# Dense graph-attention layers over two parts of the destination columns, with sums turned into columns for their reciprocals

## The chip, the cores and the metric

The kernel runs on one core of a Trainium2 chip. The metric is the device time of one execution in microseconds (us). The engines that matter here are PE (TensorE, matrix products and transposes), DVE (VectorE), ACT (ScalarE), POOL (GpSimd, which only issues scatters here) and SP (SyncE, which issues the plain transfers).

## The reference, cut to what matters

A graph of 3125 nodes and 100,000 edges goes through ten layers. Layers 4 to 9 of them are the six "dense" ones that the change touches: four layers with weights `W_std` followed by gelu, one with `W_skip`, and one of the second attention network. Each computes the following (the last one without the loops):

```python
h = x @ W; al = h @ a_src; ar = h @ a_dst
logit = leaky_relu(al[src] + ar[dst], 0.2)
m = segment_max(logit, dst)
e = exp(logit - m[dst]); z = segment_sum(e, dst)
out = segment_sum((e / z[dst])[:, None] * h[src], dst)   # + b, then gelu in the first four
```

## The kernel before, in words

The node count is padded to `NS` = 3200 = 25 blocks (`NB`) of 128 (`P`). A dense layer does not gather edges. For each block `b` of 128 source nodes it works on a 128 x 3200 matrix: 128 sources on the partitions, all destinations as columns. `edge_counts[b]` says how many edges join each pair, `absent[b]` (bf16) is a mask with a huge number where there is none. The six layers are numbered 0 to 5 here, in the order of the loop in `graph_networks`; layer 0 also makes the two tables from `totals`, layers 0 to 3 end with gelu on transposed data (`to_columns`), layers 4 and 5 hand over to `update_nodes`.

Everything is in `gat_layer`, L1407. Each engine has its own program, and only semaphores join them. DVE's program, in its order, sets the course of a layer:

1. Mask stage (L1597 to L1604, not in layer 0): one instruction over 128 x 3200 for each of the 25 blocks, which takes the minimum of `low` and (mask - al). Each waits for the one before it through `lowered`. SP loads the masks into six slots (L1461 to L1464).
2. Columns: PE transposes `low` in 25 tiles (L1496), DVE reduces seven chunks of up to 512 columns (`CHUNKS`, L1610) and makes `ucol` and `vcol` by five small operations. PE spreads both over the partitions (L1503, L1510), ACT copies `u` out of PSUM (L1548) and DVE copies `v` (L1624).
3. Weight loop (L1634 to L1645): for each block a `pair_up` (L1631: max(u + 0.8 al, v)), an exponential on ACT (L1551), and on DVE the weighting by the counts (L1644). `pair_up(b + 1)` stands ahead of the weighting of `b`. Then PE multiplies the weights with the node table, 7 chunks into 7 PSUM banks (L1518). There are three slots (`SLOTS`) for pairs and three for counts.
4. Tail: ACT copies the 65 x 3200 sums out (L1555). In layers 0 to 3 PE spreads row 64, the sum of weights, over 64 partitions (L1524), DVE takes the reciprocals of all 64 x 3200 of them (L1650) and multiplies (L1651), ACT applies gelu (L1559). In layers 4 and 5 PE transposes (L1529) and DVE copies (L1655).

POOL runs beside all of this: `Held.scatter` (L1394) issues indirect transfers, 23 for each batch, which sort edges for a later stage. Layer 0 has 10 batches, layers 1 to 4 have 5 each, layer 5 has 4 (`SHARES`, L1339). A layer is one `phase`, which ends with a barrier of all engines: the next layer begins only when POOL, too, is through with its share.

## Time and profile before

| | us |
|---|---|
| median of 3 runs | 9316.98 (9311.03 to 9320.52) |
| the profiled execution | 9331.5 |
| its span | 9329.7 |
| PE busy | 6574.4 (70%) |
| DVE busy | 7626.3 (82%) |
| ACT busy | 4875.6 (52%) |
| POOL busy | 6336.9 (68%) |

The profile covers one execution. Busy shares are means over stages that differ; the dense layers lie in the stretch from 5722.2 us, the first start of L1478, to 8013.4 us, and inside it each layer is read by its stages. A matmul of fp32 data appears as two instructions of PE, a transpose as one.

### The profile page before, as it was taken

To read this page: it belongs to the slowest core of one execution; us is meant where nothing else is said; L and a number is where in the kernel's file an instruction comes from. 1 tells how busy PE (TensorE), PEld (TensorE's weight loads), DVE (VectorE), ACT (ScalarE), POOL (GpSimd) and SP (SyncE) were. 2 spreads that over 40 slices of the span, in tenths; PEclk is the share of its full clock that TensorE was granted. 3 is DMA by queue.
4 is the path that set the end of the run, shared out by engine and by line. 5 is a ranking of instruction groups with operands and counts; after the bars stand their busy time and mean duration, and the time that the engine had idled before them with its cause. 6 is when DMAs were issued, how large, how long until landed. Compare 5 with 4: busy or idle time off the path is not lost. (4 is left out here: it accounts for less than half of the span.)

```text
span 9329.7 us, 168664 instructions
## 1 busy us (share of the span) xinstructions
PE 6574.4 (70%) x34746; PEld 4298.3 (46%) x34746; DVE 7626.3 (82%) x21823; ACT 4875.6 (52%) x10033; POOL 6336.9 (68%) x5363
## 2 busy tenths in 40 slices
PE   3776648888868888877888874264564464799996
PEld 2554425555444555545555553231221122477775
...
GB/s 110 26 25 26 25 64 166 165 165 164 159 104 156 168 165 167 166 117 142 180 182 182 180 145 162 254 239 165 194 195 188 188 156 209 95 69 69 68 70 41
DMA packets 1667479, 1285.30 MB, mean 138 GB/s; under 512 B 1400290, under 2 KB 1470002, under 8 KB 1642690
## 3 DMA queue, kind: packets, MB, share of 16 engines
...
q14 instruction: 127, 1.04, 0.0%
...
## 5 line engine op out<-in xcount | busy, mean ns | idle before, releaser
L1087 POOL DMA_INDIRECT got<-table_conv,rec x2880 | 2777.5, 964 | 1387.5 <-issue 1132.1
L1401 POOL DMA_INDIRECT edges_by_src<-held_meta,held_place x782 | 1799.3, 2301 | 526.7 <-DMA held_place<-held_slots 290.2
L1108 PE MATMUL ps_count<-hot_src,hot 128*128 128x500 f16 (+1 forms) x6720 | 1625.5, 373 | 360.2 <-DVE snap L1231 327.7
L1196 ACT ACTIVATE hot_src<-distance,ones 128x1500 f16<-128x1500 f32 (+1 forms) x720 | 1172.9, 1629 | 24.6
L329 POOL DMA_INDIRECT edges_by_dst<-send,slots x782 | 858.2, 1097 | 424.9 <-issue 237.8
L716 POOL DMA_INDIRECT got<-table_heads,rec x880 | 860.8, 978 | 327.6 <-issue 233.0
L1108 PEld LDWEIGHTS ps_count<-hot_src,hot 128*128 128x128 f16 x6720 | 638.7, 109 | 879.6 <-issue 549.2
L1518 PE MATMUL ps_dense<-dense_tiles,table_nodes 128*65 128x512 f32 (+1 forms) x2100 | 849.3, 557 | 252.2 <-DVE dense_tiles L1644 252.2
L1231 DVE TENSOR_TENSOR snap<-snap,ps_count 128x1000 f32<-128x1000 f32 (+1 forms) x720 | 910.7, 1265 | 113.6 <-DMA edge_totals<-snap 110.0
L1215 DVE TENSOR_SCALAR hot_src<-column,rec 128x1000 f16<-128x1000 f16 (+3 forms) x2160 | 1002.7, 470 | 0.0
L1189 ACT ACTIVATE distance<-column,rec 128x1000 f32<-128x1000 f16 (+1 forms) x720 | 847.3, 1177 | 0.0
L1154 PEld LDWEIGHTS ps_sum<-wval,hot 128*128 128x128 f32 x5760 | 736.1, 196 | 228.1 <-issue 211.2
L1154 PE MATMUL ps_sum<-wval,hot 128*128 128x66 f32 (+1 forms) x5760 | 780.4, 280 | 12.7 <-DVE wval L1279 6.1
L1551 ACT ACTIVATE dense_tiles<-dense_tiles,al 128x3200 f32<-128x3200 f32 x150 | 444.3, 2962 | 592.4 <-DVE dense_tiles L1631 592.4
L380 ACT ACTIVATE lo_t<-ps_lo 128x128 f32<-128x128 f32 x782 | 216.6, 277 | 900.9 <-PE ps_lo L359 900.9
L366 PE MATMUL ps_look<-taken,lo_t 128*128 128x25 f32 x1564 | 464.5, 385 | 282.9 <-issue 282.9
L1518 PEld LDWEIGHTS ps_dense<-dense_tiles,table_nodes 128*65 128x65 f32 x2100 | 280.8, 139 | 820.7 <-issue 610.4
L366 PEld LDWEIGHTS ps_look<-taken,lo_t 128*128 128x128 f32 x1564 | 392.1, 311 | 501.0 <-issue 500.6
L1169 ACT ACTIVATE turned<-ps_turn 128x256 f32<-128x256 f32 x720 | 276.1, 383 | 614.3 <-PE ps_turn L1135 609.7
L1119 PE MATMUL ps_top<-ident,top 128*128 128x128 f32 x1200 | 273.9, 294 | 405.6 <-DVE diff L1308 373.8
L1631 DVE SCALAR_TENSOR_TENSOR dense_tiles<-dense_tiles,al 128x3200 f32<-128x3200 f32 x150 | 530.8, 3542 | 7.6 <-PE ps_dense L1518 7.4
L1191 ACT ACTIVATE distance<-column,rec 128x500 f32<-128x500 f16 (+1 forms) x720 | 526.3, 731 | 0.0
...
## 6 DMA issues: line engine op xcount, KB each, us to landing
...
dense_tiles<-edge_counts SPq DMA_DIRECT2D x150, 1600.0 KB
...
```

The costliest lines, as they stand in the source:

```text
L329: pool.indirect_dma_start(records_dst, bass.IndirectOffsetOnAxis(ap=slots[0][0:part, at:at + 1], axis=0), send[0:part, n % 3, c, :], None) ...
L366: pe.matmul(ps_look[:, (c - 1) % 2, 0:NB], lo_t[:, (c - 1) % 2, :], taken[:, (c - 1) % 2, :], start=True, stop=True).then_inc(looked, 1)
L716: pool.indirect_dma_start(got[:, slot, t, :], None, table, bass.IndirectOffsetOnAxis(ap=rec[:, slot, t, 0:1].bitcast(I32), axis=0),).then_ ...
L1087: pool.indirect_dma_start(got[:, slot, t, :], None, table, bass.IndirectOffsetOnAxis(ap=rec[:, slot, t, 0:1].bitcast(I32), axis=0),).then_ ...
L1108: m = pe.matmul(ps_count[:, n, 0:size], hot16[:, sl, :], hot_src[:, sl % 2, t, at:at + size], start=t == 0, stop=t == G - 1)
L1154: m = pe.matmul(ps_sum[:, 0:VW], hot[:, sl, :], wval[:, sl % 2, t, :, :].rearrange("p h c -> p (h c)"), start=t == 0, stop=t == G - 1)
L1189: act.activation(distance[:, half:half + width], column[:, :], ACT.Square, scale=-1.0, bias=rec[:, sl, G - 1, 3:4]).then_inc(s["distance_r ...
L1196: act.activation(hot_src[:, sl % 2, G - 2:G, :].rearrange("p t s -> p (t s)")[:, width - half:2 * width], distance[:, :], ACT.Relu, scale= ...
L1215: return dve.tensor_scalar(hot_src[:, one % 2, t, 0:upto], column[:, 0:upto], rec[:, one, t, 3:4], None, ALU.is_equal)
L1231: dve.tensor_tensor(snap[:, three, :].rearrange("p (n c) -> p n c", n=banks), snap[:, (three - 1) % RING, :].rearrange("p (n c) -> p n c", ...
L1401: pool.indirect_dma_start(self.table, bass.IndirectOffsetOnAxis(ap=self.place[0:part, c:c + 1], axis=0), self.meta[0:part, c, :], None).th ...
L1518: m = pe.matmul(dn.ps[0:D + 1, c, 0:n], st.table[:, b, 0:D + 1], dn.pair[:, b % SLOTS, 512 * c:512 * c + n], start=b == 0, stop=b == NB - 1)
```

## The change

The 3200 destination columns are worked in two parts of 1536 and 1664 columns (`PARTS`). All steps over blocks run first for part 0 and then for part 1: 50 steps of half the width, `k` = 0 to 49, in place of 25. The mask stage has eight slots of half the width, the weight loop five (`SPACES`). `make_columns(0)` stands between mask steps 29 and 30, `make_columns(1)` behind the weighting of step 3; PE spreads part 1 behind its matmuls of step 5, and ACT, which now copies `v` as well as `u`, copies part 1 behind the exponential of step 7. When part 0 is summed, ACT copies it out behind the exponential of step 27.

In layers 0 to 3 the sums are no longer spread over 64 partitions before their reciprocals are taken. PE turns them into columns of 128 (a matmul with one moving column for each block, L1539 of the changed kernel), DVE takes the reciprocals of 128 x 12 or 128 x 13 numbers at once (L1688), PE spreads those over the partitions by transposes (L1545), and DVE multiplies straight from PSUM (L1692). For part 0 this is done inside the weight loop, on PE behind the matmuls of step 30 and on DVE behind the weighting of step 33.

```diff
--- before.py
+++ after.py
@@ -1339,6 +1339,13 @@
 SHARES = [range(0, 10), range(10, 15), range(15, 20), range(20, 25), range(25, 30), range(30, 34)]
 CHUNKS = [(c, min(512, NS - 512 * c)) for c in range(-(-NS // 512))]
 PROJ = [range(7 * k, min(7 * k + 7, NB)) for k in range(-(-NB // 7))]
+PARTS = [range(0, 3), range(3, len(CHUNKS))]
+PART_AT = [512 * part[0] for part in PARTS] + [NS]
+PART_BLOCKS = [range(at // P, end // P) for at, end in zip(PART_AT, PART_AT[1:])]
+WIDE = max(end - at for at, end in zip(PART_AT, PART_AT[1:]))
+SPACES = SLOTS * NS // WIDE
+MAXED_FIRST, TURN_AFTER, SPREAD_AFTER, COPY_AFTER = 5, 3, 5, 7
+OUT_AFTER, SUM_AFTER, SCALE_AFTER = NB + 2, NB + 5, NB + 8
...
-    MASKS = 2 * SLOTS
-    masks = [dn.pair[:, k // 2, (k % 2) * (NS // 2):(k % 2 + 1) * (NS // 2)].bitcast(mybir.dt.bfloat16) for k in range(MASKS)]
+    MASKS = 8
+    pair_flat, count_flat = (tiles.rearrange("p a c -> p (a c)") for tiles in (dn.pair, dn.count))
+    masks = [pair_flat[:, k * WIDE // 2:(k + 1) * WIDE // 2].bitcast(mybir.dt.bfloat16) for k in range(MASKS)]
+    steps = [(h, b) for h in range(2) for b in range(NB)]
+    cols = [slice(PART_AT[h], PART_AT[h + 1]) for h in range(2)]
+    size = [PART_AT[h + 1] - PART_AT[h] for h in range(2)]
+    all_low = [NB, NB] if totals is not None else [NB, 2 * NB]
+
+    def pair_of(k):
+        return pair_flat[:, (k % SPACES) * WIDE:(k % SPACES) * WIDE + size[k // NB]]
+
+    def count_of(k):
+        return count_flat[:, (k % SPACES) * WIDE:(k % SPACES) * WIDE + size[k // NB]]
...
         def v_bank(c):
-            return (7 + c) % 8
+            return 7 if c in (PARTS[0][0], PARTS[1][0]) else c - 1
...
-                for b in range(NB):
-                    if b >= MASKS:
-                        sp.wait_ge(lowered, b - MASKS + 1)
-                    sp.dma_start(masks[b % MASKS], absent[b]).then_inc(mask_in[b % MASKS], 16)
-            for b in range(NB):
-                if b >= SLOTS:
-                    sp.wait_ge(weighted, b - SLOTS + 1)
-                sp.dma_start(dn.count[:, b % SLOTS, :], edge_counts[b]).then_inc(count_in[b % SLOTS], 16)
+                for k, (h, b) in enumerate(steps):
+                    if k >= MASKS:
+                        sp.wait_ge(lowered, k - MASKS + 1)
+                    sp.dma_start(masks[k % MASKS][:, 0:size[h]], absent[b][:, cols[h]]).then_inc(mask_in[k % MASKS], 16)
+            for k, (h, b) in enumerate(steps):
+                if k >= SPACES:
+                    sp.wait_ge(weighted, k - SPACES + 1)
+                sp.dma_start(count_of(k), edge_counts[b][:, cols[h]]).then_inc(count_in[k % SPACES], 16)
...
+            def spread_logits(h):
+                pe.wait_ge(columns_ready, 2 * (h + 1))
+                for c in PARTS[h]:
+                    if c > PARTS[h][0]:
+                        pe.wait_ge(u_copied, c)
...
+            def spread_sums(h):
+                pe.wait_ge(out_copied, PARTS[h][-1] + 1)
+                if to_columns:
+                    for b in PART_BLOCKS[h]:
+                        m = pe.matmul(dn.ps[:, 7, b:b + 1], out[D:D + 1, b * P:(b + 1) * P], st.ones[D:D + 1, 0:1],
+                                      start=True, stop=True)
+                    m.then_inc(sums_turned, 1)
+                    pe.wait_ge(sums_ready, h + 1)
+                    for c in PARTS[h]:
+                        for k in range(CHUNKS[c][1] // P):
+                            m = pe.transpose(dn.ps[:, c, k * P:(k + 1) * P],
+                                             dn.ucol[:, 4 * c + k:4 * c + k + 1].broadcast_to([P, P]), st.ident[:, :])
+                        m.then_inc(spread, 1)
+
+            turn_low(0)
+            spread_logits(0)
+            turn_low(1)
+            for k, (h, b) in enumerate(steps):
+                if b == 0:
+                    pe.wait_ge(u_copied, PARTS[h][-1] + 1)
+                    pe.wait_ge(v_copied, PARTS[h][-1] + 1)
+                pe.wait_ge(weighted, k + 1)
+                for c in PARTS[h]:
+                    at, n = 512 * c - PART_AT[h], CHUNKS[c][1]
+                    m = pe.matmul(dn.ps[0:D + 1, c, 0:n], st.table[:, b, 0:D + 1], pair_of(k)[:, at:at + n],
+                                  start=b == 0, stop=b == NB - 1)
                 m.then_inc(used, 1)
+                if k == SPREAD_AFTER:
+                    spread_logits(1)
+                if k == SUM_AFTER:
+                    spread_sums(0)
+            spread_sums(1)
...
-            for c, n in CHUNKS:
-                act.wait_ge(u_spread, c + 1)
-                act.activation(dn.u[:, 512 * c:512 * c + n], dn.ps[:, c, 0:n], ACT.Identity).then_inc(u_copied, 1)
-            for b in range(NB):
-                act.wait_ge(paired, b + 1)
-                act.activation(dn.pair[:, b % SLOTS, :], dn.pair[:, b % SLOTS, :], ACT.Exp,
-                               bias=dn.al2[:, b:b + 1]).then_inc(exped, 1)
+            def copy_logits(h):
+                for c in PARTS[h]:
+                    at, n = 512 * c, CHUNKS[c][1]
+                    act.wait_ge(u_spread, c + 1)
+                    act.activation(dn.u[:, at:at + n], dn.ps[:, c, 0:n], ACT.Identity).then_inc(u_copied, 1)
+                for c in PARTS[h]:
+                    at, n = 512 * c, CHUNKS[c][1]
+                    act.wait_ge(v_spread, c + 1)
+                    act.activation(dn.v[:, at:at + n], dn.ps[:, v_bank(c), 0:n], ACT.Identity).then_inc(v_copied, 1)
+
+            def copy_out(h):
+                act.wait_ge(used, NB * (h + 1))
+                for c in PARTS[h]:
+                    at, n = 512 * c, CHUNKS[c][1]
+                    act.activation(out[0:D + 1, at:at + n], dn.ps[0:D + 1, c, 0:n], ACT.Identity).then_inc(out_copied, 1)
+
+            copy_logits(0)
+            for k, (h, b) in enumerate(steps):
+                act.wait_ge(paired, k + 1)
+                act.activation(pair_of(k), pair_of(k), ACT.Exp, bias=dn.al2[:, b:b + 1]).then_inc(exped, 1)
+                if k == COPY_AFTER:
+                    copy_logits(1)
+                if k == OUT_AFTER:
+                    copy_out(0)
+            copy_out(1)
...
-            for b in range(NB if totals is None else 0):
-                dve.wait_ge(mask_in[b % MASKS], 16 * (b // MASKS + 1))
-                if b == 0:
-                    dve.tensor_scalar(low[:, :], masks[0], dn.al[:, 0:1], None, ALU.subtract).then_inc(lowered, 1)
-                else:
-                    dve.wait_ge(lowered, b)
-                    dve.scalar_tensor_tensor(low[:, :], masks[b % MASKS], dn.al[:, b:b + 1], low[:, :],
-                                             ALU.subtract, ALU.min).then_inc(lowered, 1)
+            def lower(k):
+                h, b = steps[k]
+                dve.wait_ge(mask_in[k % MASKS], 16 * (k // MASKS + 1))
+                mask, into = masks[k % MASKS][:, 0:size[h]], low[:, cols[h]]
+                if b == 0:
+                    dve.tensor_scalar(into, mask, dn.al[:, 0:1], None, ALU.subtract).then_inc(lowered, 1)
+                else:
+                    dve.wait_ge(lowered, k)
+                    dve.scalar_tensor_tensor(into, mask, dn.al[:, b:b + 1], into, ALU.subtract, ALU.min).then_inc(lowered, 1)
...
+            def make_columns(h):
+                at = slice(PART_BLOCKS[h][0], PART_BLOCKS[h][-1] + 1)
+                top, tmp, al, ar = dn.top[:, at], dn.tmp[:, at], dn.al[:, at], dn.ar[:, at]
+                for c in PARTS[h]:
+                    n = CHUNKS[c][1]
+                    dve.wait_ge(low_turned, c + 1)
+                    chain.step(dve.tensor_reduce(dn.tmp[:, 4 * c:4 * c + n // P],
+                                                 dn.ps[:, c, 0:n].rearrange("p (k e) -> p k e", e=P), AX.X, ALU.min))
...
+            def scale_out(h):
+                at = slice(PART_BLOCKS[h][0], PART_BLOCKS[h][-1] + 1)
+                dve.wait_ge(sums_turned, h + 1)
+                dve.reciprocal(dn.ucol[:, at], dn.ps[:, 7, at]).then_inc(sums_ready, 1)
+                for c in PARTS[h]:
+                    at = slice(512 * c, 512 * c + CHUNKS[c][1])
+                    dve.wait_ge(spread, c + 1)
+                    dve.tensor_tensor(out[0:D, at], out[0:D, at], dn.ps[0:D, c, 0:CHUNKS[c][1]], ALU.mult).then_inc(scaled, 1)
+
+            if totals is None:
+                for k in range(NB + MAXED_FIRST):
+                    lower(k)
+                make_columns(0)
+                for k in range(NB + MAXED_FIRST, 2 * NB):
+                    lower(k)
+                dve.wait_ge(lowered, 2 * NB)
...
-            def pair_up(b):
-                if b >= SLOTS:
-                    dve.wait_ge(used, b - SLOTS + 1)
-                dve.scalar_tensor_tensor(dn.pair[:, b % SLOTS, :], dn.u[:, :], dn.al8[:, b:b + 1], dn.v[:, :],
+                make_columns(0)
+
+            def pair_up(k):
+                h, b = steps[k]
+                if b == 0:
+                    dve.wait_ge(u_copied, PARTS[h][-1] + 1)
+                    dve.wait_ge(v_copied, PARTS[h][-1] + 1)
+                if k >= SPACES:
+                    dve.wait_ge(used, k - SPACES + 1)
+                dve.scalar_tensor_tensor(pair_of(k), dn.u[:, cols[h]], dn.al8[:, b:b + 1], dn.v[:, cols[h]],
                                          ALU.add, ALU.max).then_inc(paired, 1)
...
+            for k, (h, b) in enumerate(steps):
+                if k + 1 < len(steps):
+                    pair_up(k + 1)
+                dve.wait_ge(exped, k + 1)
+                dve.wait_ge(count_in[k % SPACES], 16 * (k // SPACES + 1))
...
-                dve.scalar_tensor_tensor(dn.pair[:, b % SLOTS, :], dn.pair[:, b % SLOTS, :], 1.0, dn.count[:, b % SLOTS, :],
-                                         ALU.min, ALU.mult).then_inc(weighted, 1)
+                    dve.wait_ge(looped, own_done)
+                dve.scalar_tensor_tensor(pair_of(k), pair_of(k), 1.0, count_of(k), ALU.min, ALU.mult).then_inc(weighted, 1)
+                if k == TURN_AFTER:
+                    make_columns(1)
+                if to_columns and k == SCALE_AFTER:
+                    scale_out(0)
             if to_columns:
-                for c, n in CHUNKS:
-                    at = slice(512 * c, 512 * c + n)
-                    dve.wait_ge(spread, c + 1)
-                    chain.step(dve.reciprocal(dn.v[0:D, at], dn.ps[0:D, c, 0:n]))
-                    dve.tensor_tensor(out[0:D, at], out[0:D, at], dn.v[0:D, at], ALU.mult).then_inc(scaled, 1)
+                scale_out(1)
```

The program of DVE in layer 1 from the mask stage on, before (a name like `x24` is a count of equal instructions; `dense_tiles` holds the masks, `low`, the pairs, `u` and `v`):

```order
 L1603 SCALAR_TENSOR_TENSOR dense_tiles<-dense_tiles,al 128x3200 x24
 L1606 TENSOR_SCALAR al_27990<-al 128x25
 L1607 TENSOR_SCALAR al_27991<-al 128x25
 L1610 TENSOR_REDUCE tmp<-ps_dense 128x4 x6
 L1610 TENSOR_REDUCE tmp<-ps_dense 128x1
 L1613 SCALAR_TENSOR_TENSOR top<-tmp,al 128x25
 L1617 TENSOR_TENSOR top<-top,ar 128x25
 L1618 SCALAR_TENSOR_TENSOR top<-top 128x25
 L1619 TENSOR_TENSOR ucol<-ar,top 128x25
 L1620 SCALAR_TENSOR_TENSOR vcol<-ar,top 128x25
 L1624 COPY dense_tiles<-ps_dense 128x512 x6
 L1624 COPY dense_tiles<-ps_dense 128x128
```

The same place of DVE's program in the changed kernel:

```order
 L1665 SCALAR_TENSOR_TENSOR dense_tiles<-dense_tiles,al 128x1536 x24
 L1662 TENSOR_SCALAR dense_tiles<-dense_tiles,al 128x1664
 L1665 SCALAR_TENSOR_TENSOR dense_tiles<-dense_tiles,al 128x1664 x4
 L1673 TENSOR_REDUCE tmp<-ps_dense 128x4 x3
 L1676 SCALAR_TENSOR_TENSOR top<-tmp,al 128x12
 L1680 TENSOR_TENSOR top<-top,ar 128x12
 L1681 SCALAR_TENSOR_TENSOR top<-top 128x12
 L1682 TENSOR_TENSOR ucol<-ar,top 128x12
 L1683 SCALAR_TENSOR_TENSOR vcol<-ar,top 128x12
 L1665 SCALAR_TENSOR_TENSOR dense_tiles<-dense_tiles,al 128x1664 x20
 L1711 SCALAR_TENSOR_TENSOR dense_tiles<-dense_tiles,al_27990 128x1536 x2
 L1726 SCALAR_TENSOR_TENSOR dense_tiles<-dense_tiles 128x1536
```

The columns of part 0 have moved between mask steps, twenty more mask steps stand behind them, and DVE's copies of `v` are gone.

The end of DVE's program of layer 1 before, from the last weightings to the next layer:

```order
 L1644 SCALAR_TENSOR_TENSOR dense_tiles<-dense_tiles 128x3200 x2
 L1650 RECIPROCAL dense_tiles<-ps_dense 64x512
 L1651 TENSOR_TENSOR dense_tiles<-dense_tiles 64x512
 L1650 RECIPROCAL dense_tiles<-ps_dense 64x512
 L1651 TENSOR_TENSOR dense_tiles<-dense_tiles 64x512
```

The end of DVE's program of layer 1 in the changed kernel:

```order
 L1711 SCALAR_TENSOR_TENSOR dense_tiles<-dense_tiles,al_27990 128x1664
 L1726 SCALAR_TENSOR_TENSOR dense_tiles<-dense_tiles 128x1664 x2
 L1688 RECIPROCAL ucol<-ps_dense 128x13
 L1692 TENSOR_TENSOR dense_tiles<-dense_tiles,ps_dense 64x512 x3
 L1692 TENSOR_TENSOR dense_tiles<-dense_tiles,ps_dense 64x128
```

Before, the pair of reciprocal and product stands seven times in a row; now one small reciprocal and four products are left behind the loop.

PE's program of layer 1 before, where the weight loop ends:

```order
 L1518 MATMUL ps_dense<-dense_tiles,table_nodes 65x128
 L1518 MATMUL ps_dense<-dense_tiles,table_nodes 65x512 x6
 L1518 MATMUL ps_dense<-dense_tiles,table_nodes 65x128
 L1524 MATMUL ps_dense<-dense_tiles,ones 64x512 x6
 L1524 MATMUL ps_dense<-dense_tiles,ones 64x128
```

PE's program in the changed kernel around step 30, where the sums of part 0 are turned and spread:

```order
 L1559 MATMUL ps_dense<-dense_tiles,table_nodes 65x512 x3
 L1559 MATMUL ps_dense<-dense_tiles,table_nodes 65x128
 L1539 MATMUL ps_dense<-ones,dense_tiles 128x1 x12
 L1545 MATMUL ps_dense<-ident,ucol 128x128 x12
 L1559 MATMUL ps_dense<-dense_tiles,table_nodes 65x512 x3
 L1559 MATMUL ps_dense<-dense_tiles,table_nodes 65x128
```

The twelve transposes wait for DVE's reciprocal behind the weighting of step 33, and the matmuls of steps 31 to 33 stand behind them in PE's queue.

## Rows read from the trace of the kernel before

**Rows 1.** Stretch view, mask stage of layer 1: stretch, length, busy us, PEclk, DMA share, GB/s.
```profile
6380.00:6469.00 89.00, 0.00 (x0) 0.00 (x0) 86.47 (x25) 0.00 (x0) 81.60 (x25) 0.50 0.70 245
```

**Rows 2.** Timeline of DVE, mask stage of layer 1: start, us, instruction [idle before].
```profile
6381.52 87.64 DVE L1603 SCALAR_TENSOR_TENSOR dense_tiles<-dense_tiles,al 128x3200 f32<-128x3200 bf16 x24
...
6469.08 0.17 DVE L1606 TENSOR_SCALAR al<-al 128x25 f32<-128x25 f32 x1
```

**Rows 3.** Timeline, layer 1, from the end of the masks to the first pairs.
```profile
6470.51 0.69 DVE L1610 TENSOR_REDUCE tmp<-ps_dense 128x4 f32<-128x512 f32 x1 [1.04 <-PE ps_dense L1496]
...
6476.10 0.19 DVE L1619 TENSOR_TENSOR ucol<-ar,top 128x25 f32<-128x25 f32 x1
...
6486.74 7.01 DVE L1631 SCALAR_TENSOR_TENSOR dense_tiles<-dense_tiles,al 128x3200 f32<-128x3200 f32 x2
```

**Rows 4.** Line view of two lines in layer 3: ns min/median/max, first and last start.
```profile
L1606 DVE TENSOR_SCALAR al<-al x1: 173/173/173, 7128.0 to 7128.0; 128x25 f32<-128x25 f32 x1
...
L1631 DVE SCALAR_TENSOR_TENSOR dense_tiles<-dense_tiles,al x25: 3541/3543/3552, 7142.7 to 7305.6; 128x3200 f32<-128x3200 f32 x25
```

**Rows 5.** Timeline, one turn of the weight loop of layer 1.
```profile
6526.34 3.54 DVE L1631 SCALAR_TENSOR_TENSOR dense_tiles<-dense_tiles,al 128x3200 f32<-128x3200 f32 x1
...
6526.48 5.58 PE L1518 MATMUL ps_dense<-dense_tiles,table_nodes 128*65 128x512 f32 x14 [1.28 <-DVE dense_tiles L1644]
...
6529.80 3.48 DVE L1644 SCALAR_TENSOR_TENSOR dense_tiles<-dense_tiles 128x3200 f32<-128x3200 f32 x1
...
6533.20 3.54 DVE L1631 SCALAR_TENSOR_TENSOR dense_tiles<-dense_tiles,al 128x3200 f32<-128x3200 f32 x1
```

**Rows 6.** Line view of L1631, all layers: what DVE waited for ahead of it (us, times).
```profile
  PE ps_dense L1518: 7.4, 6
```

**Rows 7.** Timeline behind layer 5: instructions of 1600 columns on DVE and ACT.
```profile
8016.89 1.54 ACT L1730 ACTIVATE h<-h 128x1600 f32<-128x1600 f32 x1 [7.25 <-DVEq L1702]
...
8025.28 1.83 DVE L1711 TENSOR_TENSOR h<-h,stat 128x1600 f32<-128x1600 f32 x1
8027.14 1.82 DVE L1712 TENSOR_TENSOR h<-h 128x1600 f32<-128x1600 f32 x1
```

**Rows 8.** Timeline, tail of layer 0 and start of layer 1.
```profile
6322.91 6.88 DVE L1644 SCALAR_TENSOR_TENSOR dense_tiles<-dense_tiles 128x3200 f32<-128x3200 f32 x2
...
6326.44 10.95 PE L1518 MATMUL ps_dense<-dense_tiles,table_nodes 128*65 128x512 f32 x28 [1.28 <-DVE dense_tiles L1644]
...
6337.43 3.17 ACT L1555 ACTIVATE dense_tiles<-ps_dense 65x512 f32<-65x512 f32 x7 [11.45 <-PE ps_dense L1518]
...
6341.76 3.35 DVE L1650 RECIPROCAL dense_tiles<-ps_dense 64x512 f32<-64x512 f32 x1 [11.97 <-PE ps_dense L1524]
...
6345.14 0.68 DVE L1651 TENSOR_TENSOR dense_tiles<-dense_tiles 64x512 f32<-64x512 f32 x1
...
6366.97 0.40 ACT L1559 ACTIVATE dense_tiles<-dense_tiles,bias_column 64x128 f32<-64x128 f32 x1 [0.46 <-DVE dense_tiles L1651]
...
6368.26 0.32 SPq L1391 DMA_DIRECT2D held_meta<-held_records  x1
```

**Rows 9.** Timeline, tail of layer 4 and start of the update behind it.
```profile
7637.23 6.88 DVE L1644 SCALAR_TENSOR_TENSOR dense_tiles<-dense_tiles 128x3200 f32<-128x3200 f32 x2
...
7655.66 2.04 DVE L1655 COPY acc_nodes<-ps_dense 128x455 f32<-128x455 f32 x4 [11.56 <-PE ps_dense L1529]
...
7670.49 0.96 POOL L1401 DMA_INDIRECT edges_by_src<-held_meta,held_place  x1 [0.30 <-issue]
...
7675.67 0.19 DVE L1682 TENSOR_SCALAR inv<-acc_nodes 128x25 f32<-128x25 f32 x1 [17.96 <-PEq L71]
```

**Rows 10.** Timeline of POOL in layer 1: in the mask stage, and right behind it.
```profile
6448.37 3.35 POOL L1401 DMA_INDIRECT edges_by_src<-held_meta,held_place  x1 [0.31 <-issue]
...
6470.30 0.96 POOL L1401 DMA_INDIRECT edges_by_src<-held_meta,held_place  x1 [0.30 <-issue]
```

**Rows 11.** Timeline of PE, start of layer 1: small matmuls.
```profile
6368.31 10.90 PE L1478 MATMUL ps_dense<-w_ext,dense_tiles 64*128 64x66 f32 x50 [18.62 <-PEq L71]
```

101 lines of the change are left out of this document (35 added, 66 removed).

## The prediction

> **What bounds the kernel now.** I read the line view first, to place the six dense layers, then the stretch view of layer 1, and then its timeline stage by stage. DVE sets the course of a layer. In the mask stage it is busy 86.5 of 89 us, while PE and ACT do nothing [rows 1]; 24 instructions take 87.64 us, 3.65 us each [rows 2]. Between the last mask and the first pair lie 17.7 us [rows 2, 3], in layer 3 14.7 us [rows 4], in which DVE mostly waits for transposes and copies. In the weight loop one turn takes 6.86 us (6526.34 to 6533.20) and is filled by DVE's two instructions of 3.54 and 3.48 us; PE needs only 5.58 us of it [rows 5]. In the tail of layer 0 the last weighting ends at 6329.79 and layer 1 begins at 6368.26, 38.5 us later; some 27 us of that are seven reciprocals of 3.35 us, each with its product of 0.68 us [rows 8]. So mask stage and loop are bound by DVE's columns, the two stretches between them by a chain from engine to engine.
>
> There is a second bound. In layer 4 DVE is done at 7657.70, but the next phase starts at 7675.67: the last scatter of POOL is issued at 7670.49, and the barrier waits for it [rows 9]. A scatter takes 0.96 us when DVE has no long instruction, and 3.35 us, with 0.30 us ahead of it, in the mask stage [rows 10]. That is DVE's 3.65 us [rows 2]: one scatter passes per DVE instruction.
>
> **The change part by part.** Sums stand against the profiled execution (9331.5 us); its median is 14.5 us lower, and the forecast is shifted by that.
>
> *Tail, layers 0 to 3.* Counted from the end of the last weighting: PE works 3200 columns in about 5.5 us, so 1664 in 2.9. Step 48 reaches it 1.8 us before that end, hence it is done at 2 x 2.9 - 1.8 = 4.0 plus 0.1; before it was done at 7.6 (6337.39) [rows 8]. ACT copies 4 chunks in 4/7 of 3.17 = 1.8: 5.9. The thirteen matmuls that turn the sums appear nowhere in the trace; the nearest are 25 small ones in 10.90 us, 0.44 each, of 64 rows and at a low clock [rows 11]. At that price 5.7 us, at half of it 2.9; I take 5.7, since PE has just paused: 11.7. The reciprocal of 128 x 13 is bounded by 0.19 for a small operation [rows 3] and 3.35 for a big one; it writes 13 columns, so with its two hand-overs 0.5: 12.2. Transposes come at 0.85 per chunk (0.69 + 0.16, [rows 3]): first chunk 13.1, third 14.8, its product and the short one 1.0, gelu and hand-over 0.5: 16.3. The barrier costs 0.9 (6367.37 to 6368.26, [rows 8]): 17.2 for 38.5, 21.3 saved, 85 in four layers. The gelus of part 0 lie beside the turning of the sums.
>
> *Tail, layers 4 and 5.* PE gives 3.5 and the copies 1.4: 4.9 us in layer 5. Layer 4 runs 31.6 us from last weighting (7644.11) to 7675.67 [rows 9]. Its own chain ended 13.6 us behind, so now 8.7 + about 1.1 of barrier: 9.8, 21.8 saved, provided POOL is early. With instructions of half the width it is: layers 1 to 4 have 115 scatters, and mask stage and loop now hold 150 DVE instructions where 75 stood.
>
> *Between masks and pairs, layers 1 to 5.* The mean of 17.7 and 14.7 is 16.2 us, 81 in five layers. What stays on DVE: two small operations 0.4, seven reductions 4.6, ten small operations of 0.2: 7.1 with a wait, 36 in all. PE's transposes and ACT's copies of part 0 lie beside twenty mask steps (40 us). Saved: 45. If that cover failed, 4 to 8 us per layer would come back. Layer 0 has no mask stage; only the shorter first part helps it, an estimate of 3.
>
> *Start of the loop.* DVE waited 7.4 us in six layers for PE [rows 6]; five slots and half steps should remove it: 7.4.
>
> *Price of half steps in the loop.* From 25 to 1600 columns an instruction grows from 0.19 to 1.83 us [rows 3, 7]: 1.04 ns per column, 3.33 us for 3200. A turn of 6.86 [rows 5] therefore holds 6.67 of columns and 0.19 that is fixed. 25 more turns of that: 4.9 per layer, 29 in six. ACT's exponential of 1600 columns takes 1.54 [rows 7] and is hidden beside 3.5 of DVE.
>
> *Price in the mask stage.* Each step waits for the one before: 3.65 - 3.33 = 0.32 fixed. 25 more: 8 per layer, 40 in five. The chained instructions of rows 7 start 1.86 apart, only 0.19 fixed, where POOL is idle: bounds 24 and 40. I take 40, the same instruction's own row.
>
> *Added waits inside the loop.* scale_out(0) stops DVE behind step 33: reciprocal 0.3, hand-overs 0.3, first transposes 0.9, products at 0.85: 3.5. Behind PE's transposes wait the matmuls of steps 31 to 33, 2.9 each, or twice that at the low clock; DVE's pair of step 36 needs step 31. That may add 0 to 5. I take 4.5 in all, 18 in four layers. ACT's eight copies of part 1 hold back the exponential of step 8 by some 4 us, of which DVE covers 3 to 4: 1 per layer, 6 (bounds 0 and 18). Out-copies of part 0, 1.4 us, fit in ACT's slack.
>
> Sum: saved 85 + 4.9 + 21.8 + 45 + 3 + 7.4 = 167; added 29 + 40 + 18 + 6 = 93. Net 74 less: 9257.5 for such an execution, 9243 for the median. Bounds of unseen terms: masks -16, sum matmuls -11, waits in the loop -12 to +32; together 9212 to 9275.
>
> **The rivals.**
>
> *Scatters do not follow the shorter instructions (slower).* If POOL kept its pace in time, one scatter in 3.65 or 3.43 us, layers 1 to 4 would send 27 in the mask stage and 51 in the loop, 7 ahead and about 5 between; the other 25 would run after the loop at 1.26 each, 32 us plus 4 of landing, in place of a tail of 17. Against 74 saved that gives back about 19 in layers 1 to 3 and 26 in layer 4, 83 in all: 9326, and where the scatters between the stages get no room either, 5 per layer more: 9346. It decides as soon as POOL's end passes the tail's. For it: POOL closes layer 4 today. Against it: 3.35 + 0.30 equals DVE's pitch, which is no property of POOL [rows 2, 10].
> The Trainium skill (SBUF — State Buffer, Who interferes with whom) says that an instruction of VectorE with two SBUF inputs blocks only GpSimd work that reads SBUF, and infers that descriptor generation is not held up by it; by that rule the slow scatters had another cause, and this rival would hold. The trace disagrees so far: the scatter is 3.35 us beside such instructions and 0.96 without, and the measurement decides.
>
> *The mask transfers become the bound.* A row falls from 6.4 to 3.1 KB. The stage now moves 245 GB/s at a share of 0.70 [rows 1], a ceiling near 350; needed will be 206 (393 KB in 1.9 us). Were the ceiling halved, 20.5 MB would take 117 us for 97, 98 more in five layers: 9341. Count rows stay above 6 KB, as long as mask rows are today.
> The Trainium skill (DMA: Bandwidth & Descriptors, Measured) asks for transfers of at least 1 MiB and shows 341 GB/s there, 138 at 64 KB; halving goes against it. No row here shows a transfer of 400 KB alone.
>
> *PE becomes the bound at a low clock.* PE stands at 0.50 through the mask stage [rows 1]. At 1.2 GHz a half step of 1536 columns would take 5.3 us against DVE's 3.4. Over all of part 0 in six layers that is 283 more: 9526; it passes the time before from 7 such half steps per layer. Against it: the loop holds PE at 81% now and would at 79 or 75%.
>
> *Waits in the loop are larger*: 10 us per layer more than nothing, not 4: 9278.
>
> **How the numbers follow.** The forecast 74 in 100, larger waits 14, scatters 6, transfers 3, PE 3. What a measurement can tell from no change is 0.2%, 19 us: 9298 to 9336. Faster 0.89, same 0.05, slower 0.06. The range 9212 to 9283 reaches into the larger waits.
>
> **What would show it.** Right: pitch of 1.9 to 2.1 us in the masks and 3.5 per half step; first pair at once behind the last mask; 17 us from last weighting to the next layer; scatters of about 1.5 us that end in mid-loop, layer 4 closing 10 us behind its last weighting. Wrong: scatters still above 3 us; idle DVE ahead of masks with a DMA as releaser; PE as releaser of L1711 in many steps; a gap above 6 us behind step 33.

## The result: 94.8 us less, and where they went

The changed kernel takes 9223.94 us, the median of four runs (9221.88 to 9228.71); the kernel before, run four times beside it, takes 9318.75 (9311.03 to 9327.27). The ratio is 0.990 with a 95% interval of 0.9887 to 0.9913. The forecast was 9243 with a range of 9212 to 9283: faster, as forecast, by 19 us more than forecast.

The page of the changed kernel, its span, engine totals and the scatters' group (the numbers behind the bar are busy us and mean ns, then idle us before them):

```profile
span 9222.6 us, 170286 instructions
...
PE 6594.7 (72%) x34990; PEld 4310.1 (47%) x34990; DVE 7586.8 (82%) x22217; ACT 4942.3 (54%) x10225; POOL 5789.3 (63%) x5363
...
L1408 POOL DMA_INDIRECT edges_by_src<-held_meta,held_place x782 | 1239.9, 1586 | 893.4 <-DMA held_place<-held_slots 656.9
```

The profiled spans differ by 107.1 us (9329.7 and 9222.6), more than the medians do. They split at two instants that both programs have, the first load of held records in layer 0 and the first instruction of the update behind layer 5: 9.1 us lie ahead of the six dense layers and 5.4 behind them, where the change edits nothing, and 92.6 between. Only these 92.6 are argued about here. Added up over the six layers, each from its first load of held records to the next layer's (layers 4 and 5: to the update), it is 2266.5 us before and 2173.2 after, 93.3 less.

| us, layers 0 to 5 | before | after |
|---|---|---|
| layer | 646.1, 331.4, 327.3, 328.3, 320.3, 313.1 | 628.6, 311.1, 312.5, 311.2, 301.5, 308.3 |
| last mask to first pair, layers 1 to 5 | 17.5, 15.1, 14.6, 15.0, 17.6 | 0.1 or less |
| weight loop | 172.9, 173.5, 172.9, 173.2, 172.7, 181.0 | 184.4, 184.1, 185.1, 184.0, 180.6, 188.3 |
| last weighting to the end of the layer | 38.5, 39.5, 38.5, 39.4, 31.6, 14.2 | 15.2, 15.2, 14.7, 16.4, 9.5, 9.3 |
| last scatter starts, after the layer's start | 505.8, 314.5, 314.0, 315.3, 315.1, 281.9 | 476.7, 209.1, 209.1, 209.6, 210.6, 175.5 |

So the loops became 60 us longer in all, as half steps, the columns of part 1 and the scaling of part 0 now lie in them. The mask stages became longer, too: from the first mask to the last they took 89.7 to 89.8 us and take 100.3 to 100.7, of which 2.95 are the columns of part 0. The stretches between masks and pairs and the tails give back more than both cost.

**Masks to pairs.** Timeline of DVE in the changed kernel, layer 1 (start, us, instruction, [idle before]); it answers to [rows 2, 3]:

```profile
6354.35 46.03 DVE L1665 SCALAR_TENSOR_TENSOR dense_tiles<-dense_tiles,al 128x1536 f32<-128x1536 bf16 x24
6400.31 1.08 DVE L1662 TENSOR_SCALAR dense_tiles<-dense_tiles,al 128x1664 f32<-128x1664 bf16 x1
...
6409.53 2.14 DVE L1673 TENSOR_REDUCE tmp<-ps_dense 128x4 f32<-128x512 f32 x3
...
6412.48 4.01 DVE L1665 SCALAR_TENSOR_TENSOR dense_tiles<-dense_tiles,al 128x1664 f32<-128x1664 bf16 x2
...
6453.54 3.55 DVE L1711 SCALAR_TENSOR_TENSOR dense_tiles<-dense_tiles,al 128x1536 f32<-128x1536 f32 x2
```

The columns of part 0 are built (2.95 us, 6409.53 to 6412.48) behind four steps of part 1 and ahead of the other twenty, and the first pair follows the last mask at once. 24 steps of 1536 columns take 46.03 us, 1.918 each.

**The tail.** Timeline of all engines at the end of layer 0, which answers to [rows 8]:

```profile
6322.80 3.72 DVE L1726 SCALAR_TENSOR_TENSOR dense_tiles<-dense_tiles 128x1664 f32<-128x1664 f32 x2
...
6324.73 5.80 PE L1559 MATMUL ps_dense<-dense_tiles,table_nodes 128*65 128x512 f32 x16 [0.65 <-DVE dense_tiles L1726]
...
6330.57 1.73 ACT L1601 ACTIVATE dense_tiles<-ps_dense 65x512 f32<-65x512 f32 x4 [5.98 <-PE ps_dense L1559]
...
6332.35 3.06 PE L1539 MATMUL ps_dense<-ones,dense_tiles 1*128 1x1 f32 x26 [1.82 <-ACT dense_tiles L1601]
...
6335.45 0.24 DVE L1688 RECIPROCAL ucol<-ps_dense 128x13 f32<-128x13 f32 x1 [8.93 <-PE ps_dense L1539]
...
6336.90 0.68 DVE L1692 TENSOR_TENSOR dense_tiles<-dense_tiles,ps_dense 64x512 f32<-64x512 f32 x1 [1.21 <-PE ps_dense L1545]
...
6341.68 0.32 SPq L1398 DMA_DIRECT2D held_meta<-held_records  x1
```

From the last weighting's end (6326.52) to layer 1 (6341.68) are 15.2 us. PE ends 4.0 behind the weighting, ACT 5.8, the turned sums are there at 8.9, the reciprocal of 128x13 lasts 0.24, and the first product starts at 10.4.

**Layer 4's end**, which answers to [rows 9]:

```profile
7564.74 3.72 DVE L1726 SCALAR_TENSOR_TENSOR dense_tiles<-dense_tiles 128x1664 f32<-128x1664 f32 x2
...
7574.99 2.04 DVE L1736 COPY acc_nodes<-ps_dense 128x455 f32<-128x455 f32 x4 [6.52 <-PE ps_dense L1570]
...
7578.01 0.19 DVE L1763 TENSOR_SCALAR inv<-acc_nodes 128x25 f32<-128x25 f32 x1 [0.97 <-PEq L71]
```

The update starts 0.98 us behind the last copy; before it waited 17.96 for the barrier, in which POOL was the late one [rows 9].

**POOL.** View of the scatters' line in layer 1 (ns min/median/max, first and last start):

```profile
L1408 POOL DMA_INDIRECT edges_by_src<-held_meta,held_place x115: 957/1428/2464, 6344.9 to 6550.8; - x115
```

The same view of the kernel before:

```profile
L1401 POOL DMA_INDIRECT edges_by_src<-held_meta,held_place x115: 952/3100/3700, 6371.3 to 6682.8; - x115
```

And the timeline of POOL in the second part of the mask stage, which answers to [rows 10]:

```profile
6432.02 1.75 POOL L1408 DMA_INDIRECT edges_by_src<-held_meta,held_place  x1 [0.30 <-issue]
```

The median was 3100 ns in layer 1 before, and the last of 115 started 314 us into the layer; now it is 1428 and 209. POOL's busy time in the dense stretch fell from 1799 to 1240 us with the same 782 scatters.

### The profile page after: what moved, and what is told of

The parts are those of the page before. It is cut to its first block and busy times, and to the rows that moved or that the text cites. A ratio compares the mean times of both kernels' runs of the same rounds, so it can differ in the third digit from the quotient of the medians.

```text
span 9222.6 us, 170286 instructions
## 1 busy us (share of the span) xinstructions
PE 6594.7 (72%) x34990; PEld 4310.1 (47%) x34990; DVE 7586.8 (82%) x22217; ACT 4942.3 (54%) x10225; POOL 5789.3 (63%) x5363
## 3 DMA queue, kind: packets, MB, share of 16 engines
q0 software_dynamic: 171168, 267.28, 17.5%
## 5 line engine op out<-in xcount | busy, mean ns | idle before, releaser
L1408 POOL DMA_INDIRECT edges_by_src<-held_meta,held_place x782 | 1239.9, 1586 | 893.4 <-DMA held_place<-held_slots 656.9
L1559 PE MATMUL ps_dense<-dense_tiles,table_nodes 128*65 128x512 f32 (+1 forms) x2100 | 877.7, 564 | 177.9 <-DVE dense_tiles L1726 177.9
L1606 ACT ACTIVATE dense_tiles<-dense_tiles,al 128x1536 f32<-128x1536 f32 (+1 forms) x300 | 488.6, 1631 | 743.3 <-DVE dense_tiles L1711 743.3
L1711 DVE SCALAR_TENSOR_TENSOR dense_tiles<-dense_tiles,al 128x1536 f32<-128x1536 f32 (+1 forms) x300 | 562.0, 1875 | 4.2 <-ACT dense_tiles L1595 3.9
L1726 DVE SCALAR_TENSOR_TENSOR dense_tiles<-dense_tiles 128x1536 f32<-128x1536 f32 (+1 forms) x300 | 544.2, 1815 | 3.5 <-ACT dense_tiles L1606 2.7
```

Of the source, the lines that this page charges most:

```text
L1408: pool.indirect_dma_start(self.table, bass.IndirectOffsetOnAxis(ap=self.place[0:part, c:c + 1], axis=0), self.meta[0:part, c, :], None).th ...
L1559: m = pe.matmul(dn.ps[0:D + 1, c, 0:n], st.table[:, b, 0:D + 1], pair_of(k)[:, at:at + n], start=b == 0, stop=b == NB - 1)
```

## Experiments

The kernels below ran on another chip of the same kind, where the kernel before takes 9347.5 us. The totals there differ ahead of the dense layers, so layers are compared by their own sums: the changed kernel run again (the last experiment) has 2174.6 us in its six layers, against 2173.2 above. The layers of the kernel before, 2266.5 us, were read on the first chip only. On the second one its version without scatters has 2249.0, and with the 16.2 us that layer 4 loses there 2265.2, so the two chips agree within 1.5 us.

### The turned sums alone

The kernel before, with whole columns, whose 25 sums are turned and spread as in the change:

```diff
+for b in range(NB):
+    m = pe.matmul(dn.ps[:, 7, b:b + 1], out[D:D + 1, b * P:(b + 1) * P], st.ones[D:D + 1, 0:1], ...)
...
+dve.reciprocal(dn.ucol[:, :], dn.ps[:, 7, 0:NB]).then_inc(sums_ready, 1)
-chain.step(dve.reciprocal(dn.v[0:D, at], dn.ps[0:D, c, 0:n]))
```

> The kernel before with one part of the change alone: the sums are turned into 25 columns for one reciprocal of 128 x 25 and spread by transposes; blocks stay whole, 25 steps. Theory (DVE's wide reciprocals and, behind them, POOL's pace): the chain of the tail of layer 0 shrinks from 38.5 to about 7.6 (PE) + 3.2 (copies) + 25 x 0.24 (turning) + 0.6 + 1.2 + 7 products at 0.85 + 1.5 = 26 us, so 12 us less. In layers 1 to 3 POOL's last scatter plus 4 us of landing is then the end of the layer (27.7, 30.3 and 31.6 us behind the last weighting where the kernel before had 39.4, 38.4 and 39.5): 12, 8 and 8 us less. Layer 4 keeps its 31.6 us. Total about 40 us faster, 9277. Rival (POOL is not the bound there): 12 to 14 us in each of four layers, 50 to 55 us faster, and the next layer follows the last gelu by 0.9 us in layers 1 to 3.

Measured: ratio 0.9968 (0.9955 to 0.9980), 26 us of the total where 40 were expected; the layers add up to 2233.7 us, 32.8 less than before. Timeline of its layer 1's end, and below it the turned sums of layer 2:

```profile
6688.24 9.18 PE L1524 MATMUL ps_dense<-ones,dense_tiles 1*128 1x1 f32 x50 [3.27 <-ACT dense_tiles L1562]
...
6697.45 0.32 DVE L1655 RECIPROCAL ucol<-ps_dense 128x25 f32<-128x25 f32 x1 [20.09 <-PE ps_dense L1524]
...
6703.74 0.95 POOL L1401 DMA_INDIRECT edges_by_src<-held_meta,held_place  x1 [0.30 <-issue]
...
6708.87 0.32 SPq L1391 DMA_DIRECT2D held_meta<-held_records  x1
...
7011.77 10.82 PE L1524 MATMUL ps_dense<-ones,dense_tiles 1*128 1x1 f32 x50 [3.27 <-ACT dense_tiles L1562]
```

Layer 0's tail falls from 38.5 to 28.5. In layers 1 to 3 it falls to 31.5, 30.0 and 32.8. Layer 4 has no turned sums in this kernel, and its tail stays at 30.3 (31.6 before). POOL starts its last scatter at 315.4, 314.6, 315.9 and 316.0 us of layers 1 to 4, which are 320.5, 322.0, 321.0 and 321.2 long.

What ended each layer is read from its last ACT instruction, behind which the next layer starts after 0.9 us when nothing else is late, as in layer 0. In layers 1 and 3 ACT is through 3.9 and 5.1 us before the next layer: POOL holds them up by 3.0 and 4.2. Layer 2 ends 0.9 us behind ACT, by its own chain: its fifty instructions for the turned sums took 10.82 us at a granted clock of 0.50, where those of the other three layers took 9.14 to 9.25 at 0.59 to 0.60. So POOL bounds two of the three layers, as expected, and the third shows the rival's sign; with the last scatter starting at 315 us, as it does beside DVE instructions of full width, no layer from 1 to 4 could be much shorter than 320 us.

### The two parts alone

The changed kernel with the wide spreading of the sums and wide reciprocals, per chunk of 512:

```diff
-dve.reciprocal(dn.ucol[:, at], dn.ps[:, 7, at]).then_inc(sums_ready, 1)
+chain.step(dve.reciprocal(dn.v[0:D, at], dn.ps[0:D, c, 0:CHUNKS[c][1]]))
```

> The changed kernel with its other part alone: two parts, 50 half steps, but the sums spread over 64 partitions by matmuls and reciprocals of 64 x 512 as in the kernel before, part 0 in the loop behind step 33. Theory: against the changed kernel the loop's stop behind step 33 is 3 x 4.0 = 12 us in place of 3.7, and the tail about 21 us in place of 15.2: 15 us per layer in four layers, 58 us slower than the changed kernel, about 9282, so some 36 faster than before. That and the columns alone (40) sum to less than the 95 of both, since only half steps let POOL finish early and only then the short tail counts in full. Rival (the two parts add up without each other): 55 us faster than before if columns alone give 40.

Measured: ratio 0.9966 (0.9954 to 0.9979), 30 us of the total where 36 were expected; layers 2232.6, 33.9 less than before. The tail of layers 0 to 3 is 21.5 and the loop 192.3 to 192.6, against 15.2 and some 184.3 with turned sums: the wide reciprocals cost 6.3 behind the loop and 8.1 inside it, 14.4 per layer. Layer 4's tail, which has no reciprocals, is 9.9 here, so its 22 us are all gained by the half steps. Timeline of DVE at the end of its layer 0:

```profile
6369.77 3.35 DVE L1683 RECIPROCAL dense_tiles<-ps_dense 64x512 f32<-64x512 f32 x1 [6.94 <-PE ps_dense L1540]
6373.15 0.68 DVE L1684 TENSOR_TENSOR dense_tiles<-dense_tiles 64x512 f32<-64x512 f32 x1
```

The two halves give 32.8 and 33.9 alone and 93.3 together; 26.6 us belong to neither. Most of it is found at two places. The first is the end of layers 1 to 3 with turned sums alone: POOL took back 3.0 and 4.2 us in layers 1 and 3, and the low clock some 1.5 in layer 2. The second is where the reciprocals lie. In the old order turned sums save 10 to 11 us of a tail (leaving POOL and the clock aside), as the turning of all 25 stands in the chain. In two parts they save some 14 per layer, as PE turns part 0 while DVE goes on with its steps, and DVE is held only for the products. That is some 15 us in four layers, and some 24 of the 26.6 with the first; the rest is not assigned. The early last scatter is thus a part of the gain of the half steps that shows, in the layers with gelu, only when the tail is short too.

### The cover taken away

Part 0's columns are built behind all 25 steps of part 1 instead of behind five:

```diff
-MAXED_FIRST, TURN_AFTER, SPREAD_AFTER, COPY_AFTER = 5, 3, 5, 7
+MAXED_FIRST, TURN_AFTER, SPREAD_AFTER, COPY_AFTER = NB, 3, 5, 7
```

> The changed kernel with make_columns(0) behind all 50 mask steps and not behind 30 of them, so that nothing hides the spreading and copying of part 0. Theory: each of layers 1 to 5 waits as layer 0 does (8.7 us from the end of the masks to the first pair, of which 3.4 are work of DVE): 5.3 more per layer, 27 us slower than the changed kernel, about 9251. Rival (the cover is worth nothing, since DVE would be idle elsewhere): no change.

Measured: ratio 0.9929 (0.9912 to 0.9945), 22 us slower than the changed kernel on this chip by the totals and 31.6 by the layers (2206.2); 8.3 to 8.7 us lie between last mask and first pair. DVE's timeline there:

```profile
6485.59 0.16 DVE L1683 SCALAR_TENSOR_TENSOR vcol<-ar,top 128x12 f32<-128x12 f32 x1
6491.07 3.55 DVE L1711 SCALAR_TENSOR_TENSOR dense_tiles<-dense_tiles,al 128x1536 f32<-128x1536 f32 x2 [5.31 <-ACT dense_tiles L1595]
```

From the first mask to the first pair a layer takes 5.5 to 5.9 us more, 28 in five layers, and 5.3 of each is the wait of the last row. That is what the order in which the parts are interleaved is worth. The other 3 of the 31.6 us lie mainly ahead of the masks, where nothing was edited. The prediction had said 4 to 8 if this cover failed.

### What the fixed part of a mask step is

Two running minima, taken in turn by even and odd steps and joined by one more instruction, so that a step waits for the last but one:

```diff
-mask, into = masks[k % MASKS][:, 0:size[h]], low[:, cols[h]]
+mask, into = masks[k % MASKS][:, 0:size[h]], (low, other)[b % 2][:, cols[h]]
-dve.wait_ge(lowered, k)
+dve.wait_ge(lowered, low_at(k) - 1)
+if b == NB - 1:
+    dve.tensor_tensor(low[:, cols[h]], low[:, cols[h]], other[:, cols[h]], ALU.min)
```

> The changed kernel with two running minima in the mask stage: even blocks into low, odd blocks into the tile of u, which is free then, joined by one minimum at the end of each part. A step then waits for the one before the last. Theory (the fixed 0.32 us of a mask step is mostly the wait on the step before it): the pitch falls from 1.92 and 2.05 us to 1.7 to 1.8 and 1.85 to 1.95, 46 steps by 0.12 to 0.22 = 5.5 to 10 us, 1.7 for one more step at double rate in each part, less 3.9 for the two joins: 3.3 to 7.9 per layer, 16 to 40 us faster than the changed kernel, about 9195. Rival (the fixed part is in the instruction itself, or POOL's scatter holds the port at each boundary): pitch unchanged, 2 us per layer slower, 9235.

Measured: ratio 0.9867 (0.9850 to 0.9883), 41 us faster than the changed kernel on this chip by the totals and 32.8 by the layers (2141.8). DVE's timeline in its mask stage:

```profile
6388.04 39.85 DVE L1669 SCALAR_TENSOR_TENSOR dense_tiles<-dense_tiles,al 128x1536 f32<-128x1536 bf16 x23
6427.92 1.76 DVE L1672 TENSOR_TENSOR dense_tiles<-dense_tiles 128x1536 f32<-128x1536 f32 x1
```

Its stretch view (columns as in [rows 1]), and below it that of the changed kernel:

```profile
6390.00:6427.00 37.00, 0.00 (x0) 0.00 (x0) 37.00 (x22) 0.00 (x0) 30.58 (x22) 0.50 0.82 234
```

```profile
6360.00:6400.00 40.00, 0.00 (x0) 0.00 (x0) 37.82 (x22) 0.00 (x0) 33.60 (x22) 0.50 0.77 209
```

A step takes 39.85 / 23 = 1.733 us where it took 1.918. Steps of 1536 and 1664 columns differ by 2.051 - 1.918 = 0.133, 1.04 ns per column, so 1.60 is columns and the fixed part falls from 0.32 to 0.13. So 0.19 of the 0.32 goes when a step no longer waits for the one just before it. DVE's busy time is 37.00 of 37.00 here and 37.82 of 40.00 in the changed kernel. There 22 steps leave 2.18 us idle, 0.10 between one and the next; here the idle time is gone and a step also starts some 0.08 ahead of the end of the one before (each lasts 1.81, and they start 1.73 apart).

The chained pair of [rows 7] waits for its predecessor too, and only 0.03 us lie between the two, where masks have 0.10. A mask step stands behind two waits (for its mask and for `lowered`), that pair behind one, and it is another operation; what makes the difference was not tested.

From the first mask to the first pair the five layers gain 35 us: 0.19 on 230 steps, some 0.8 on the ten second steps, which are now tensor_scalar and shorter, less 18.2 for the ten joins. In layer 1 the turned sums of the tail took 5.48 us where they take 3.06 at the high clock, which takes 2.4 back.

The Trainium skill (VectorE: DVE Perf Modes, The DRAIN you can't avoid) reports eight copies in 13.88 us both with a semaphore behind each and with one only behind the last. No run here leaves a semaphore out: every mask step sets one in both kernels. What costs 0.19 us is the wait for the step just before, and the changed kernel has 240 of them.

### Without the scatters

In both kernels the records of layers 1 to 5 are loaded but not scattered (552 of 782 scatters are left out, so the later passes read other records and the output differs):

```diff
-held.scatter(pool, batches, held_in)
+if batches[0] == 0:
+    held.scatter(pool, batches, held_in)
+else:
+    pool.wait_ge(held_in, 32)
```

> The kernel before without POOL's scatters of layers 1 to 5 (552 of 782 are left out; those of layer 0 stay). Theory (POOL's pace is the second bound and does nothing else): layer 4 ends 14.5 us behind its last weighting and not 31.6, 17 us less; layers 1 to 3 and 5 end as before (39 and 14 us). Total 17 us faster than before. If the scatter at each boundary also holds DVE up, the mask pitch falls from 3.65 towards 3.59 us (the chained instructions of 1600 columns behind layer 5 have a gap of 0.03, those of the masks 0.10): 1.7 per layer, 8 more. Rival (the late end of layer 4 is the transfer's, not POOL's): it is also gone then, but then in the changed kernel, too, scatters would end late, and they end at 209 of 311 us.

> The changed kernel without POOL's scatters of layers 1 to 5. Theory (with half steps POOL is through in mid-loop and bounds nothing): no layer gets shorter by more than the boundary effect. If a mask step's fixed 0.32 us is the wait on the step before alone, nothing changes, 0 us. Rival (0.07 of the 0.32 us is POOL taking the port at each boundary): pitches of 1.85 and 1.98 for 1.92 and 2.05, 3.4 us per layer, 17 us faster than the changed kernel. The weight loop's pitch did not change when POOL had finished in layer 0 and should not here.

Measured in the kernel before: the mask stage still takes 87.64 us, to the hundredth as in [rows 2], and layer 4's tail shrinks from 31.6 to 15.4. DVE's timeline, layer 1, and the end of layer 4:

```profile
6408.44 87.64 DVE L1606 SCALAR_TENSOR_TENSOR dense_tiles<-dense_tiles,al 128x3200 f32<-128x3200 bf16 x24
...
7681.31 2.97 PE L1532 MATMUL ps_dense<-ident,dense_tiles 65*128 65x65 f32 x25 [3.27 <-ACT dense_tiles L1558]
...
7685.80 0.19 DVE L1685 TENSOR_SCALAR inv<-acc_nodes 128x25 f32<-128x25 f32 x1 [0.94 <-PEq L71]
```

Measured in the changed kernel: layers 2174.8 us, against 2174.6 with the scatters; mask steps the same again:

```profile
6377.47 46.04 DVE L1668 SCALAR_TENSOR_TENSOR dense_tiles<-dense_tiles,al 128x1536 f32<-128x1536 bf16 x24
```

So POOL slows DVE's mask steps by nothing: the 0.32 is not its doing. It only ended layer 4 late before (16.2 us; 17 were expected), and now it ends nothing. DVE slows POOL, one way only. The totals of these two can't be compared with the kernel before (9426.0, ratio 1.0081, interval 1.0063 to 1.0099; and 9349.93, ratio 1.0002, interval 0.9992 to 1.0012): behind the dense layers they take 1408.8 and 1396.4 us, where the full kernels take 1316.3 and 1311.0. I think that the records that were never scattered send these later passes another way, but did not measure it.

### A shorter last part

Two minima as above, and parts of four and three chunks (2048 and 1152 columns), with four slots for pairs:

```diff
-PARTS = [range(0, 3), range(3, len(CHUNKS))]
+PARTS = [range(0, 4), range(4, len(CHUNKS))]
```

> Two running minima in the mask stage (as in the run before) and parts of 2048 and 1152 columns in place of 1536 and 1664: four slots in the loop in place of five. Theory: the last part's matmuls, copies, turned sums and products get shorter by 0.9 + 0.6 + 0.5 + 0.9: 2.9 us in the tails of layers 0 to 3, 1.5 in 4 and 5, 14 us in all; one more chunk to scale in mid-loop costs 0.85 in four layers, 3. Net 11 us faster than the two minima with parts of three and four chunks. Rival (four slots are too few when PE is held up behind step 33, 16 transposes and three steps): DVE waits for PE in the loop, with PE as the releaser of the pairs, 3 to 6 us per layer, 0 to 15 us slower.

Measured: 9215.63 us, ratio 0.9861 (0.9843 to 0.9878), layers 2131.6, another 10.2 less; the tails of layers 0 to 3 are 12.0, 11.4, 11.2 and 11.2, those of 4 and 5 are 7.8 and 7.6, and the loops 179.4 to 187.8. It is the fastest kernel of this study, though against two minima alone the gain is told by the layers and not by the totals (9215.63 and 9223.51, whose intervals overlap). The tails of layers 0, 2 and 3 lose 3.4 to 3.6 us, layer 1's 5.7 (its turned sums had been slow there) and those of 4 and 5 2.1 and 1.7, since all that is paid behind the loop, PE's last chunks, the copies and the turned sums, goes by the last part's 1152 columns. Against that stand somewhat longer loops in layers 0 to 3, with four products in the middle instead of three. Timeline of PE at the end of its layer 1:

```profile
6663.63 2.42 PE L1543 MATMUL ps_dense<-ones,dense_tiles 1*128 1x1 f32 x18 [1.33 <-ACT dense_tiles L1605]
```

### The changed kernel again

No edit; it gives the measure for this chip.

> The changed kernel itself, unaltered, as the measure for the runs beside it on this chip: 93 to 96 us faster than before, a ratio of 0.990, and dense layers of 2173 us in all (first load of layer 0 to the update behind layer 5) where the kernel before has 2267.

Measured: 9264.33 us, ratio 0.9909 (0.9891 to 0.9926), layers 632.6, 310.4, 310.3, 310.6, 302.1 and 308.6, together 2174.6. The layers came out as expected; the total is 83 us below the kernel before on this chip and not 93 to 96. The turned sums took 3.06 us in all four tails here.

## Why the prediction held, and where it was off

Direction, range and mechanism held: the gain comes out of the tails and of the stretch between masks and pairs, the price lies in half steps. Term by term, in us over all layers:

| term | forecast | measured |
|---|---|---|
| tails of layers 0 to 3, saved | 85 | 155.9 - 61.5 = 94.4 |
| tail of layer 4, saved | 21.8 | 31.6 - 9.5 = 22.1 |
| tail of layer 5, saved | 4.9 | 4.9 |
| masks to pairs, layers 1 to 5, saved | 45 | 46.3 |
| layer 0's first part, saved | 3 | 3.2 |
| start of the loop, saved | 7.4 | 7.4 |
| fixed part of half steps in the loop | 29 | 31 |
| the same in the mask stage | 40 | 39 |
| scaling of part 0 inside the loop | 18 | 15 |
| wait for ACT at step 8 | 6 | 2.7 |
| net | 74 | 90.6 by these terms, 93.3 by the layers |

The masks' term is 79.8 before, less 33.5 after: 0.1 of idle, 2.95 and 3.3 for the two sets of columns and 0.4 of small operations, in each of five layers. The mask stage's term is by how much the time from the first mask to the last grew, less the 2.95 of columns. Some 3 us of the 93.3 stand in no term: about 2 lie in the opening stretches ahead of the masks, which vary by up to 1.7 us from layer to layer in one kernel, and about 1 in the loops; I leave them unassigned.

One bound does not follow from the prediction's own terms: its unseen terms reach 16 + 11 + 12 = 39 us below the forecast, 9204, where it wrote 9212. And the reciprocals with their products, put at some 27 us of layer 0's tail, take 25.2, as the seventh has only 128 columns; no term rests on it.

**The step that was most off is the price of the turned sums.** The prediction took thirteen of them at 5.7 us, from 25 small matmuls in 10.90 at a low clock [rows 11], "since PE has just paused". Measured are 3.06, 3.52, 3.06 and 4.70 in layers 0 to 3, 14.3 for 22.8, 8.5 less. The tails gave 9.4 beyond their forecast: 7.3 as the new ones are shorter than 17.2 (the turned sums' 8.5, less some 1.2 in what follows them), and 1.9 as two of the old ones were 39.4 and 39.5 us long, where the prediction took layer 0's 38.5 for all. PE pauses only 1.8 us there. Timeline of PE at the end of layer 3:

```profile
7265.99 4.70 PE L1539 MATMUL ps_dense<-ones,dense_tiles 1*128 1x1 f32 x26 [1.81 <-ACT dense_tiles L1601]
```

Stretch view of the turned sums in layer 0 and in layer 3 (columns as in [rows 1]):

```profile
6332.30:6335.40 3.10, 3.05 (x26) 2.98 (x26) 0.00 (x0) 3.07 (x4) 0.00 (x0) 0.98 0.03 5
7268.00:7271.50 3.50, 3.16 (x15) 3.08 (x16) 0.25 (x1) 1.19 (x2) 0.00 (x0) 0.50 0.00 0
```

With a granted clock of 0.98 an instruction takes 3.06 / 26 = 0.118 us; in layer 3, after the same pause, the clock stands at 0.50 (1.2 GHz) and 15 instructions take 3.16, 0.21 each. With the turned sums alone, PE had idled 3.27 us in each of the four layers, and 50 instructions took 9.14 to 10.82, 0.18 to 0.22 each, at granted clocks of 0.60 to 0.50. The rows at hand gave two prices, 5.7 and half of it; the lower was the nearer in three layers of four.

**Waits inside the loop** were put at 4.5 us per layer for the scaling of part 0; they are 3.74. Timeline of all engines in layer 0:

```profile
6257.97 3.29 PE L1539 MATMUL ps_dense<-ones,dense_tiles 1*128 1x1 f32 x24
...
6265.90 0.22 DVE L1688 RECIPROCAL ucol<-ps_dense 128x12 f32<-128x12 f32 x1
6266.17 2.42 PEld L1545 LDWEIGHTS ps_dense<-ident,ucol 128*128 128x128 f32 x12 [5.00 <-DVE ucol L1688]
6266.17 2.82 PE L1545 MATMUL ps_dense<-ident,ucol 128*128 128x128 f32 x12 [4.91 <-DVE ucol L1688]
6267.32 0.68 DVE L1692 TENSOR_TENSOR dense_tiles<-dense_tiles,ps_dense 64x512 f32<-64x512 f32 x1 [1.21 <-PE ps_dense L1545]
...
6269.64 1.94 DVE L1711 SCALAR_TENSOR_TENSOR dense_tiles<-dense_tiles,al 128x1664 f32<-128x1664 f32 x1
```

DVE is held from 6265.90 to 6269.64. What the prediction feared behind it, matmuls of steps 31 to 33 that reach DVE's pairs through the slots, didn't come: PE stands as a releaser of L1711 nowhere, and of the upper bound of 32 us nothing was used. The same holds for ACT: its delays of the weightings add up to 2.7 us in six layers, 0.45 per layer where 1 was taken. One of them, in layer 1:

```profile
6487.85 1.76 DVE L1726 SCALAR_TENSOR_TENSOR dense_tiles<-dense_tiles 128x1536 f32<-128x1536 f32 x1 [0.27 <-ACT dense_tiles L1606]
```

**Half steps in the loop.** Two of them take 3.40 and 3.67 us, 7.07 for the 6.86 of [rows 5]: 0.21 more per turn where 0.19 was taken. Their pitch, layer 1:

```profile
6458.67 1.81 DVE L1711 SCALAR_TENSOR_TENSOR dense_tiles<-dense_tiles,al 128x1536 f32<-128x1536 f32 x1
...
6460.40 1.75 DVE L1726 SCALAR_TENSOR_TENSOR dense_tiles<-dense_tiles 128x1536 f32<-128x1536 f32 x1
...
6462.07 1.81 DVE L1711 SCALAR_TENSOR_TENSOR dense_tiles<-dense_tiles,al 128x1536 f32<-128x1536 f32 x1
```

**Masks.** The choice between 24 and 40 us, made by the instruction's own row, was right (39). The prediction had named POOL's being idle as a possible reason for the 0.19 of [rows 7]; the kernels without scatters rule POOL out for the masks, and what makes the rows differ stays open.

**The rivals.** *Scatters that keep their pace in time* (9326 to 9346) fell: their median went from 3.10 to 1.43 us, they ended at 209 of 311 us, and layer 4's barrier no longer waits for them. One scatter passes per DVE instruction, of whatever width: in the first mask part the stretch view counts 22 on each. *The mask transfers* (9341) did not bound anything: 209 GB/s moved at a share of 0.77. But the headroom was less than taken. From 245 GB/s at 0.70 [rows 1] the prediction reckoned a ceiling near 350; with rows of half the length it is 209 / 0.77 = 271, and with two minima DVE still did not wait at 234 GB/s and a share of 0.82. *PE at a low clock* (9526) did not occur in the loop: its mean granted clock was 0.93 to 0.98 over the six loops. *Larger waits in the loop* (9278) did not either.

The Trainium skill (SBUF — State Buffer, Who interferes with whom) infers that an instruction of VectorE with two SBUF inputs does not hold up descriptor generation. The experiments settle what the prediction left to the measurement: a scatter takes 0.96 us without such an instruction beside it, 1.43 to 1.75 beside half steps and 3.10 to 3.35 beside full ones. Whether it is the generation or the reading of the offsets in SBUF that waits, no run here tells.
